# Layer two's attention with the output weights first, query features split by token tile, and an altered order at the kernel's end

## The diff under test

The key-value product is made turned (24 products of 256 columns instead of 12 of 512) and multiplied with the output weights at once (kvp, 24 products of 512); the queries then multiply that result (12 products of 512 instead of 24 of 256 before the output weights). Query features of tile 1 are made behind tile 0's output product. The graph aggregate's pieces, the sum of key features, the denominators and the low parts of the queries are placed anew. The four keep_clock products are removed. VectorE's affine of tile 0 (ln4) stands between tile 1's statistics and its normalisation. At the end, half of tile 0's Wf1 product and its scales come before tile 1's turn, the rest behind it; ScalarE copies both halves of tile 1's turned sums, and VectorE multiplies tile 0's Wf1 product straight from its bank.

```diff
             pe.wait_ge(sem("raw_used"), RAW_STATIC - UNSPLIT + 1)
-            features(0, "k1", 6)
+            features(0, "k1", (6, 6), range(NT))
             norms("k1", flat(xn), 0)
             pe.wait_ge(sem("q1_f"), nth("q1_f", 2))
             pe.wait_ge(sem("q1_fs"), nth("q1_fs", 2))
             for tt in range(NT):
                 tokens_out("v1_done", (4, 5), V1, tt)
-            features(1, "q1", 2)
+            features(1, "q1", (2, 3), (0,))
             pe.wait_ge(sem("k1_nb"), 1)
             norms("q1", fa, 8)
             pe.wait_ge(sem("sup_lo"), nth("sup_lo", 2))
-            aggregate("agg1_done", 1, 1, (0,))
-
+            aggregate("agg1_done", 1, 0, (0,))
+            pe.wait_ge(sem("kp_lo"), nth("kp_lo", 1))
+
+            pe.wait_ge(sem("v1_lo"), nth("v1_lo", 2))
+            for kt in range(KT):
+                for tt in range(NT):
+                    a = slice(tt * D + kt * P, tt * D + (kt + 1) * P)
+                    b = slice(tt * M1, (tt + 1) * M1)
+                    ins = mm3(bank[(6, 3)[kt // 2]][:, (kt % 2) * T:(kt % 2 + 1) * T], v_hi[:, a], v_lo[:, a],
+                              kf_hi[:, b], kf_lo[:, b], tt == 0, tt == NT - 1)
+                if kt % 2 == 1:
+                    ins.then_inc(sem("kv1_done"), 1)
             pe.wait_ge(sem("q1_nb"), nth("q1_nb", 1))
             pe.wait_ge(sem("kp_lo"), nth("kp_lo", 1))
             for tt in range(NT):
@@ -820,37 +836,39 @@
                 pe.matmul(bank[7][:, 0:M1], ones[:, :], kf_hi[:, a], start=(tt == 0), stop=False)
                 ins = pe.matmul(bank[7][:, 0:M1], ones[:, :], kf_lo[:, a], start=False, stop=(tt == NT - 1))
             ins.then_inc(sem("ksum1_done"), 1)
-            pe.wait_ge(sem("v1_lo"), nth("v1_lo", 2))
-            for m in range(2):
-                if m == 1:
-                    for tt in range(NT):
-                        pe.wait_ge(sem("qp"), tt + 1)
-                        for c in range(2):
-                            ins = pe.transpose(bank[3][:, c * T + tt * P:c * T + (tt + 1) * P],
-                                               fb[:, tt * M1 + c * P:tt * M1 + (c + 1) * P], ident[:, :])
-                    ins.then_inc(sem("qp_turned"), 1)
-                for tt in range(NT):
-                    a = slice(tt * M1 + m * P, tt * M1 + (m + 1) * P)
-                    b = slice(tt * D, (tt + 1) * D)
-                    ins = mm3(bank[(6, 2)[m]][:, :], kf_hi[:, a], kf_lo[:, a], v_hi[:, b], v_lo[:, b], tt == 0,
-                              tt == NT - 1)
-                ins.then_inc(sem("kv1_done"), 1)
-            aggregate("agg1_done", 1, 0)
-            pe.wait_ge(sem("qp_lo"), nth("qp_lo", 1))
+
+            def turn_queries(tt):
+                pe.wait_ge(sem("qp"), tt + 1)
+                for c in range(2):
+                    ins = pe.transpose(bank[(6, 5)[tt]][:, tt * T + c * P:tt * T + (c + 1) * P],
+                                       fb[:, tt * M1 + c * P:tt * M1 + (c + 1) * P], ident[:, :])
+                ins.then_inc(sem("qp_turned"), 1)
+
+            def out_parts(tt):
+                return [(qf_hi[:, m * T + tt * P:m * T + (tt + 1) * P], qf_lo[:, m * T + tt * P:m * T + (tt + 1) * P],
+                         v_hi[:, m * D:(m + 1) * D], v_lo[:, m * D:(m + 1) * D]) for m in range(2)]
+
+            weights_ready(pe, PROJ1)
+            pe.wait_ge(sem("kv1_hi"), nth("kv1_hi", 2))
+            parts = token_parts(xT_hi, xT_lo, PROJ1, 0)
+            early(bank[4][:, :], parts, "a")
             pe.wait_ge(sem("kv1_lo"), nth("kv1_lo", 2))
-            for kt in range(KT):
-                for m in range(2):
-                    a = slice(m * D + kt * P, m * D + (kt + 1) * P)
-                    b = slice(m * T, (m + 1) * T)
-                    ins = mm3(bank[4 + kt // 2][:, (kt % 2) * T:(kt % 2 + 1) * T], xT_hi[:, a], xT_lo[:, a],
-                              qf_hi[:, b], qf_lo[:, b], m == 0, m == 1)
-                if kt % 2 == 1:
-                    ins.then_inc(sem("y1_turned"), 1)
+            turn_queries(0)
+            after_low(bank[4][:, :], parts, "a", "kv1_lo", 2).then_inc(sem("kvp_done"), 1)
+            grouped(bank[5][:, :], token_parts(xT_hi, xT_lo, PROJ1, 1), "a", "kv1_lo", 2).then_inc(sem("kvp_done"), 1)
+            pe.wait_ge(sem("qp0_lo"), nth("qp0_lo", 1))
+            pe.wait_ge(sem("y1_lo"), nth("y1_lo", 1))
+            parts = out_parts(0)
+            mm3(bank[2][:, :], *parts[0], True, False)
+            aggregate("agg1_done", 1, 0, (1,))
+            pe.wait_ge(sem("y1_hi"), nth("y1_hi", 2))
+            grouped(bank[2][:, :], parts[1:], "b", "y1_lo", 2, False).then_inc(sem("p1_done"), 1)
+            features(1, "q1", (2, 3), (1,))
+            aggregate("agg1_done", 1, 1, (0,))
+            turn_queries(1)
             aggregate("agg1_done", 1, 1, (1,))
-            weights_ready(pe, PROJ1)
-            pe.wait_ge(sem("y1_hi"), nth("y1_hi", 2))
-            for tt in range(NT):
-                grouped(bank[2 + tt][:, :], token_parts(v_hi, v_lo, PROJ1, tt), "a", "y1_lo", 2).then_inc(sem("p1_done"), 1)
+            pe.wait_ge(sem("qp1_hi"), nth("qp1_hi", 1))
+            grouped(bank[3][:, :], out_parts(1), "a", "qp1_lo", 1).then_inc(sem("p1_done"), 1)
 
...
             turn("ln4", 0, True)
-            keep_clock(4, 0, st_hi[:, :])
             pe.wait_ge(sem("static_scaled"), 1)
             for kt in range(KT):
...
             last_down("ffn1", BLOCKS - 1, GROUPS - 1)
-            def f1(tt):
-                pe.wait_ge(sem("sums_act"), tt + 1)
-                for kt in range(KT):
-                    if kt == KT // 2:
-                        pe.wait_ge(sem("sums_dve"), tt + 1)
+            def f1(tt, kts):
+                for kt in kts:
+                    if tt == 0:
+                        pe.wait_ge(sem("sums_act"), 1)
+                        pe.wait_ge(sem("sums_dve"), 1)
+                    else:
+                        pe.wait_ge(sem("sums_act"), 2 + kt // 2)
                     ins = pe.matmul(bank[2 + tt][0:64, 0:P], wf1s[:, kt, :],
                                     fa[:, kt * T + tt * P:kt * T + (tt + 1) * P], start=(kt == 0), stop=(kt == KT - 1))
-                ins.then_inc(sem("f1_done"), 1)
+                if kt == KT - 1:
+                    ins.then_inc(sem("f1_done"), 1)
 
             def scales(tt):
                 pe.wait_ge(sem("ln5_rstd"), nth("ln5_rstd", tt + 1))
@@ -937,13 +957,14 @@
                           stop=True).then_inc(sem("f2_done"), 1)
 
             halves_of = ((0, D // 2), (D // 2, D))
-            f1(0)
+            f1(0, (0, 1))
+            scales(0)
             turn_sums(1)
-            scales(0)
+            f1(0, (2, 3))
+            f1(1, range(KT))
+            scales(1)
             pe.wait_ge(sem("wf2_in"), 32)
             pe.wait_ge(sem("f2_ones"), 1)
-            f1(1)
-            scales(1)
             f2(4, 0, *halves_of[0])
             f2(6, 0, *halves_of[1])
             f2(5, 1, *halves_of[0])
...
                 high("v1", v_hi[:, tt * D:(tt + 1) * D], xn[:, tt, :], "v1_f", tt + 1)
             act.wait_ge(sem("q1_nb"), nth("q1_nb", 1))
-            act.wait_ge(sem("q1_feat"), 1)
-            for tt in range(NT):
-                act.activation(fb[:, tt * M1:(tt + 1) * M1], bank[2][:, tt * M1:(tt + 1) * M1], ACT.Exp,
+
+            def query_exp(tt):
+                act.wait_ge(sem("q1_feat"), tt + 1)
+                act.activation(fb[:, tt * M1:(tt + 1) * M1], bank[2 + tt][:, tt * M1:(tt + 1) * M1], ACT.Exp,
                                bias=nrm[:, 1, tt:tt + 1]).then_inc(sem("qp"), 1)
+
+            def high_query(tt):
+                high(f"qp{tt}", query_cols(qf_hi, tt), query_bank(tt), "qp_turned", tt + 1, M1 ** -0.5)
+
+            query_exp(0)
+            for h in range(2):
+                high("kv1", xT_hi[:, h * D:(h + 1) * D], bank[(6, 3)[h]][:, :], "kv1_done", h + 1)
             high_block(12)
-            high("qp", qf_hi[:, :], bank[3][:, :], "qp_turned", 1, M1 ** -0.5)
+            high_query(0)
             for m in range(2):
-                high("kv1", xT_hi[:, m * D:(m + 1) * D], bank[(6, 2)[m]][:, :], "kv1_done", m + 1)
-            for h in range(2):
-                high("y1", v_hi[:, h * 512:(h + 1) * 512], bank[4 + h][:, :], "y1_turned", h + 1)
+                high("y1", v_hi[:, m * D:(m + 1) * D], bank[4 + m][:, :], "kvp_done", m + 1)
+            query_exp(1)
...
 
-            def copy_turned(tt):
+            def copy_turned(tt, h):
                 act.wait_ge(sem("sums_turned"), tt + 1)
-                act.activation(fa[:, 0:2 * T].rearrange("p (k t) -> p k t", k=2)[:, :, tt * P:(tt + 1) * P],
-                               bank[6 + tt][:, 0:2 * P].rearrange("p (k t) -> p k t", k=2), ACT.Copy)\
-                   .then_inc(sem("sums_act"), 1)
+                act.activation(fa[:, 2 * h * T:2 * (h + 1) * T].rearrange("p (k t) -> p k t", k=2)[:, :, tt * P:(tt + 1) * P],
```

(111 more changed lines are left out.)

## The program it belongs to

```python
x = x + gnn1(ln(x)) + mix1(ln(x))     # the stretch of the change
x = x + ffn1(ln(x))                   # its last part is the end of the kernel

def gnn1(xn):                         # support = xn @ W, summed over edges into dst
    return segment_sum((xn @ weight)[src] * edge_vals, dst) + bias

def mix1(xn):
    k, q, v = split(xn @ w_qkv.T + b_qkv)
    kp = exp(k @ w_feat.T - 0.5 * sum(k * k)) / sqrt(256)
    qp = exp(q @ w_feat.T - 0.5 * sum(q * q)) / sqrt(256)
    denom = qp @ kp.sum(axis=tokens)
    y = (qp @ (kp.T @ v)) / (denom + 1e-8)
    return y @ w_proj.T + b_proj

def ffn1(h0):                         # 64 experts, top 2, and a shared expert
    hmoe = moe(ln(h0)) + shared(ln(h0))
    f = silu(ln(hmoe) @ Wf1 + bf1) @ Wf2 + bf2
    return hmoe + f
```

## Baseline

| what | value |
| --- | --- |
| median of 3 runs | 269.94 us (269.83 to 269.95) |
| profiled execution, its own time | 269.35 us |
| its span, first to last instruction | 267.2 us |
| mean granted TensorE clock | 1.000 |
| TensorE products busy | 260.5 us (97%) |
| VectorE busy | 207.3 us (78%) |
| ScalarE busy | 136.1 us (51%) |
| chain that ended last, by engine | PE 94%, DVE 3%, DMA 1%, ACT 1% |

### Profiler output for the unedited kernel

How to read it: one execution, slowest core, us unless ns; L and a number is a source line. 1 busy time by engine, 2 the same in 40 slices (tenths; PEclk the granted TensorE clock), 3 DMA queues, 4 the chain that set the end, 5 groups by cost and what they waited for, 6 DMA issues and landing times.

```text
span 267.2 us, 4317 instructions
## 1 busy us (share of the span) xinstructions
PE 260.5 (97%) x1583; PEld 225.3 (84%) x1583; DVE 207.3 (78%) x398; ACT 136.1 (51%) x208; POOL 17.3 (6%) x30
## 2 busy tenths in 40 slices
PE   6999999999999989999999999999999999999995
PEld 6999988887776679987878989899898988989873
DVE  7989899789788587866879999996866768683245
ACT  4678836557443065686135875554345544452022
POOL 4100000000100109000030000000000000000010
PEclk9999999999999999999999999999999999999999
DMA  5997340005344129513500726975454631000002
GB/s 137 381 406 243 132 157 0 2 0 167 148 155 142 59 88 343 175 64 128 189 0 4 244 99 218 380 292 183 157 172 155 261 144 54 0 0 0 2 0 79
DMA packets 7662, 37.14 MB, mean 139 GB/s; under 512 B 1589, under 2 KB 1845, under 8 KB 3680
## 3 DMA queue, kind: packets, MB, share of 16 engines
q1 hardware_dynamic: 7504, 36.91, 38.5%
q10 hardware_dynamic: 144, 0.03, 0.1%
HBM read 36.42 MB, written 0.52 MB: 138 GB/s over the span
## 4 chain that ended last, share of the span: by engine, by line
PE 94%; DVE 3%; DMA 1%; ACT 1%; issue 0%; POOL 0%; DVEq 0%; POOLq 0%
PE bank L424 21%; PE bank L425 20%; PE bank L426 20%; PE bank L492 6%; PE bank L442 4%; PE bank L431 4%; PE bank L433 3%; PE bank L491 3%; PE bank L504 3%; PE bank L467 2%; PE bank L925 1%; PE bank L699 1%; PE bank L936 1%; DMA edge_i<-edges 1%; PE bank L459 1%; PE bank L598 1%
## 5 line engine op out<-in xcount | busy, mean ns | idle before, releaser
L1215 DVE TENSOR_TENSOR w_lo<-raw,w_hi 128x2048 fp32r<-128x2048 f32 x29 | 66.0, 2286 | 12.3 <-ACT w_hi L967 12.3
L967 ACT ACTIVATE w_hi<-raw 128x2048 fp32r<-128x2048 f32 x30 | 57.2, 1914 | 18.9 <-PE bank L426 18.9
L424 PE MATMUL bank<-xT_hi,w_hi 128*128 128x256 f32 x176 | 50.5, 287 | 0.0
L426 PE MATMUL bank<-xT_hi,w_lo 128*128 128x256 f32 x176 | 49.6, 282 | 0.0
L425 PE MATMUL bank<-xT_lo,w_hi 128*128 128x256 f32 x176 | 49.6, 282 | 0.0
L424 PEld LDWEIGHTS bank<-xT_hi,w_hi 128*128 128x128 f32 x176 | 33.6, 191 | 0.8 <-DVE w_lo L1215 0.3
L425 PEld LDWEIGHTS bank<-xT_lo,w_hi 128*128 128x128 f32 x176 | 33.6, 191 | 0.4
L426 PEld LDWEIGHTS bank<-xT_hi,w_lo 128*128 128x128 f32 x176 | 33.6, 191 | 0.0
L424 PE MATMUL bank<-w_hi,wide_hi 128*128 128x512 f32 x80 | 31.9, 398 | 0.0
L426 PE MATMUL bank<-w_hi,wide_lo 128*128 128x512 f32 x80 | 31.6, 395 | 0.0
L425 PE MATMUL bank<-w_lo,wide_hi 128*128 128x512 f32 x80 | 31.6, 395 | 0.0
(11 more groups left out here) (337 smaller groups left out, 551.0 us busy)
## 6 DMA issues: line engine op xcount, KB each, us to landing
raw<-stream SPq DMA_DIRECT2D x31, 1024.0 KB, 4.9
raw<-stream SPq DMA_DIRECT2D x8, 256.0 KB, 5.7
xs<-x SPq DMA_DIRECT2D x2, 256.0 KB, 5.1
rows<-rows SPq DMA_DIRECT2D x1, 512.0 KB, 7.9
rows<-rows SPq DMA_DIRECT2D x1, 256.0 KB, 5.5
out<-xs SPq DMA_DIRECT2D x1, 256.0 KB, 2.0
out<-xs SPq DMA_DIRECT2D x2, 128.0 KB, 1.9
b2s<-b SPq DMA_DIRECT2D x1, 128.0 KB, 9.2
```

Source lines behind the costliest of these rows:

```text
L424: pe.matmul(o, a_hi, b_hi, start=first, stop=False)
L426: return pe.matmul(o, a_lo, b_hi, start=False, stop=last)
L967: act.activation(w_hi[i % SLOTS][:, :], raw[:, r % RAWS, :], ACT.Copy).then_inc(sem("hi_cut"), 1)
L1215: dve.tensor_tensor(w_lo[i % SLOTS][:, :], raw[:, raw_index(i) % RAWS, :], f32(w_hi[i % SLOTS][:, :]), ALU.subtract).then_inc(sem("raw_use ...
```

## On the chip

The edit hardly moved the run time (+0.19%).

The changed kernel takes 270.27 us (median of 20 runs, 269.58 to 270.86) against 269.67 us (median of 20 runs, 269.42 to 270.17): 1.0019 times the time of before, interval 1.0013 to 1.0025, so 0.5 us slower by the ratio (0.6 us by the medians) where 0.8 us faster was forecast. The profiled execution took 270.62 us, its span is 268.5 us, the granted TensorE clock 1.000, which is its 2.4 GHz level.

The account below looks back on a forecast made before the run. TensorE was taken to bound this stretch. From 269.94 us, 0.6 us at the attention and 0.2 us at the end were subtracted, giving about 269.1 us, expected between 268.4 and 269.9; faster by over 0.2% had chance 0.63.

Parts of the forecast that it names:

- 0.6 us off layer two's attention: Attention: tile 1's transpose would start near 139.6 instead of 140.20 us, and dense TensorE would pass 0.6 us to the end.
- 0.2 us off the kernel's end: Kernel's end: half the first product plus the scales goes before the second turn, the rest behind; about 0.2 us gained.
- tile 1's residual sum 0.3 us earlier: Attention, VectorE: tile 1's residual sum, still needing the last product, was put 0.3 us earlier than 136.82 us.
- the columns multiplied are the same: Attention, TensorE: the new association of products does not alter the number of columns multiplied.
- the 0.93 us of clock-keeping products: Attention: four removed products free 0.93 us, most becoming a wait, with TensorE idle some 0.8 us before tile 1's transpose.
- 0.5 us earlier: Attention: tile 0's transpose should follow the last product directly, about 0.5 us earlier, not all of it gained.
- tile 1's chain of 3.1 us: Attention: from the start of tile 1's residual sum to the end of its normalisation, 3.1 us, slightly overlapped by the affine.
- The other side: Wait before tile 1's transpose: granted clock falls, a few microseconds of products at half speed, about 271 us; slower given 0.12.

## Afterwards

### Why the prediction was wrong

**The main cause.** The forecast took 0.6 us off layer two's attention and 0.2 us off the kernel's end; they got 0.48 and 0.34 us longer. The kernel became 0.5 us slower because two new waits cost more than the change gains. First, the sum of key features was moved behind the key-value product, but not in the table from which wait values are summed, so each of ScalarE's two copies of the key-value product waited for one stage too many. With the table in order, and no instruction moved, TensorE's wait there fell from 0.80 to 0.31 us and the attention by 0.49 us. Second, at the end, VectorE no longer copies half of tile 1's turned sums first, so its residual addition of tile 1 came to run beside GpSimd's inverse root of tile 1, which then took 1.17 us instead of 0.55; with the addition held until the root was done, the end fell from 6.33 to 5.81 us. With both mended the kernel took 269.20 us where before took 269.56 us (ratio 0.9983, 0.9972 to 0.9995). Against the changed kernel's 1.0019 that is 0.36%, about 1.0 us, and the stretches give 0.49 + 0.52 us.

**The step that failed at the attention: tile 1's residual sum 0.3 us earlier.** The forecast placed it 18.9 us after the query features, against 19.21 us before; it came at 19.86 us. In the kernel before, the last product of tile 1's attention ended at 18.84 us, and the sum then waited for VectorE, which was normalising tile 0. So 18.9 us holds only if that product ends no later in the new order, for which the forecast gave no reason but that the columns multiplied are the same. It ended at 19.82 us, 0.98 us later, and the sum followed at once. Half of this, 0.49 us, is the stale wait before the product with the output weights, where the forecast named no wait. The other half was put at nothing too: even with the table in order the last product ends at 19.33 us and the sum comes at 19.37 us, 0.16 us later than before. By the starts of its products, TensorE then stands some 0.2 us before the key-value product and 0.5 us before the product with the output weights (0.31 us by the profile), where before it stood 0.3 and 0.25 us, and the queries are turned in two groups instead of one, some 0.1 us more. This division of the other half is read from the trace and was not tested. Equal columns in a new order did not take equal time.

**What was right at the attention.** That the 0.93 us of clock-keeping products would turn into a wait before tile 1's turn was right in kind; the forecast said most of it, and it was all, 0.59 us there and 0.35 us before tile 0's first product with the next weights. With both waits mended, putting the four products back moved neither the turn (22.52 us after the query features without them, 22.51 with them) nor the time (ratio 0.9983 against 0.9984). Tile 0's chain was taken off the path: its residual sum came 15.29 us after the query features instead of 16.20, and its turn followed the last product without a wait, as forecast. But that product came late, so the turn stood at 19.66 us instead of 19.35, not 0.5 us earlier (19.17 us with the table in order). Even that bought next to nothing, since tile 1's chain of 3.1 us behind the last product set the time, as the forecast had it.

**The end: 0.2 us gained.** The order of products did give 0.18 us (5.99 to 5.81 us), but only with the residual addition held back. The failed step is a term put at nothing: the forecast followed TensorE and ScalarE, did not ask what VectorE would run beside GpSimd, and that cost 0.52 us. The kernel before already showed the effect for tile 0, whose root took 0.83 us beside its residual addition, and 0.55 us for tile 1, where the addition came later.

**The other side.** The slower outcome that was named, a granted clock that falls without the clock-keeping products, did not occur: the granted clock is 1.000 over every profiled span, with a wait of 0.60 us by the profile before tile 1's turn.

**What stays open.** With both waits mended the attention is 0.07 us shorter up to tile 1's turn and 0.01 us up to the second block; which hand-over keeps it from gaining more was not tried. The two stretches of the changed kernel add up to 0.82 us, while the timed difference is 0.5 us (0.35 to 0.67). The part ahead of the change takes between 117.41 and 118.00 us in these profiles for the same instructions; whether that accounts for the difference was not tried.

### What to carry to other kernels

Where wait values are summed from a table of stages, moving a stage in one engine's program means moving it in the table. A stale entry that waits too long gives no wrong result; it shows as an engine that sits idle past the work it needs, here ScalarE for 2.67 us before two copies in a row. The same entry can end another wait too early, which here did no harm only because its consumer ran late. Work removed beside a chain of dependent steps can turn into waits of the same length, here all of 0.93 us; ask first which chain ends last after the removal. A new order of the same columns has waits of its own; follow the last product of the new order before placing what hangs on it. On a path through a small operation of GpSimd, look at what VectorE runs at that moment.

### What the runs showed of the hardware

GpSimd's power operation on 128 x 1 numbers takes 0.55 us by itself. Beside VectorE's addition of two 128 x 512 SBUF tiles it ends about 0.4 us after that addition: at 263.27 us, the addition at 262.85 us, and for tile 0 at 258.73 and 258.33 us. Holding the addition back restored 0.55 us. In the kernel before, the root of tile 0 took 0.83 us beside such an addition and ended 0.40 us after it. The addition itself kept its 0.67 to 0.69 us in every case. The Trainium skill says in SBUF — State Buffer, Who interferes with whom, that a VectorE instruction with two SBUF inputs contends with a GpSimd instruction that reads SBUF; the trace agrees, 1.17 us against 0.55. The same section says that the order of issue decides which of the two blocks. By the profile the root starts 0.08 us ahead of the addition and is still the one that is held up; spans on GpSimd are rough, so the order of issue is not settled by these runs.
